# Image means for layer 1's routing on four column tiles, statistics inside the stages, collecting inside the experts' block

## The edit

The change has five parts. (1) The block of statistics is gone: means and variances are computed at the start of the attention, Fourier and image-routing blocks, and the inverse deviations come in four parts of eight tiles, each awaited by the tile that needs it. (2) At the kernel's start the setup block waits for four loads only; the nine others are awaited inside the first attention. PE's waits for scaled weights and for the ones move behind its first transposes. (3) In the route blocks the running sum over tiles is one scan, and the one-hot products exchange their operands: the narrow one-hots are the weights, on four column tiles (two where there are more than 32 expert tiles), and the wide ones move; the result is copied, transposed and summed. (4) In layer 1 the weights are slices of a picker (one column of 1/196 in zeros), the normalised tiles move, on four column tiles that sum as the tiles are normalised; the result is copied, transposed and summed. (5) The collecting runs in the experts' block, after its last tile.

```diff
 # setup
-            for dst, src in weights:
+            for dst, src in soon:               # wqk, wv, qkb, ident
                 sp.dma_start(dst, src).then_inc(weights_in, 16)
-            for dst, src in constants:
-                sp.dma_start(dst, src).then_inc(loaded, 16)
-            sp.wait_ge(loaded, 16 * len(constants))
+            for dst, src in later:              # rel8, onehot, vb, rel4, wo, before, iota, tile_no, codes
+                sp.dma_start(dst, src).then_inc(chip.later, 16)
+            sp.wait_ge(weights_in, 16 * len(soon))
...
-            dve.wait_ge(weights_in, 16 * len(weights))
+            dve.wait_ge(weights_in, 16 * len(soon))
 # statistics: norm_stats() and its block are gone; two helpers, used in route() already, are called in its place
-            pool.tensor_tensor(chip.rstd[:], var[:], chip.mhalf[:], ALU.pow).then_inc(s_rstd, 1)
+def inverse_deviation(chip, pool, var, s_var, s_rstd):
+    pool.wait_ge(s_var, 1)
+    for at in range(0, NT, NT // RSTD_PARTS):
+        part = slice(at, at + NT // RSTD_PARTS)
+        pool.tensor_tensor(chip.rstd[:, part], var[:, part], chip.mhalf[:, part], ALU.pow).then_inc(s_rstd, 1)
 # attention
+            inverse_deviation(chip, pool, var, s_var, s_rstd)
+            if layer == 0:
+                pool.wait_ge(chip.later, chip.all_later)
...
+            mean_and_variance(chip, dve, dif, var, s_step, s_var, 1e-6)
             dve.tensor_scalar(chip.wqk[:, :, C:], chip.wqk[:, :, C:], HD ** -0.5, None, ALU.mult).then_inc(s_weights, 1)
...
+                if t * RSTD_PARTS % NT == 0:
+                    dve.wait_ge(s_rstd, t * RSTD_PARTS // NT + 1)
                 ins = dve.tensor_scalar(xn[:, j], chip.res[:, t], chip.mean[:, t:t + 1], chip.rstd[:, t:t + 1], ALU.subtract, ALU.mult)
...
-            pe.wait_ge(s_weights, 3)
-            pe.wait_ge(s_ones, 1)
             def fill(c, n):
                 kind, a, b = fills[n]
+                if c == 0 and n == 2 * DUOS:
+                    pe.wait_ge(s_weights, 3)
+                if c == 0 and n == 4 * DUOS:
+                    pe.wait_ge(s_ones, 1)
+                    if layer == 0:
+                        pe.wait_ge(chip.later, chip.all_later)
 # route
+    WIDE = 32 if n_tiles <= 32 else 64
+    PARTS = P // WIDE
...
-                    ins = pe.matmul(banks[:, MAP, 0:n_tiles], oh_row[:, g % 2, j], oh_tile[:, g % 2, j],
-                                    start=g == 0 and j == 0, stop=g == GROUPS - 1 and j == PICKS_G - 1)
+                    q = j % PARTS * WIDE
+                    ins = pe.matmul(banks[q:q + WIDE, MAP, 0:P], oh_tile[:, g % 2, j], oh_row[:, g % 2, j],
+                                    start=g == 0 and j < PARTS, stop=g == GROUPS - 1 and j >= PICKS_G - PARTS)
                 ins.then_inc(s_map, 1)
+            pe.wait_ge(s_by_tile, 1)
+            pe.transpose(banks[:, MAP_TURNED, 0:P], by_tile[:], chip.ident[:]).then_inc(s_map, 1)
...
+            step(dve.tensor_tensor_scan(sofar[:].rearrange("p e t -> p (e t)"), fresh[:].rearrange("p e t -> p (e t)"),
+                                        shares[:].rearrange("p e t -> p (e t)"), 0.0, ALU.mult, ALU.add))
...
-            while shift < NT:
-                dve.tensor_copy(b[:, 0:shift], a[:, 0:shift])
-                step(dve.tensor_tensor(b[:, shift:], a[:, shift:], a[:, 0:NT - shift], ALU.add))
-                a, b, shift = b, a, 2 * shift
...
+            dve.tensor_copy(by_tile[:], banks[:, MAP, 0:P]).then_inc(s_by_tile, 1)
+            dve.wait_ge(s_map, GROUPS + 1)
+            step(dve.tensor_reduce(code[:], banks[:, MAP_TURNED, 0:P].rearrange("p (q n) -> p n q", q=PARTS)[:, 0:n_tiles], AX.X, ALU.add))
 # route_images
-            pe.wait_ge(s_xn, NT // 4)
+            for k in range(NT // 4):
+                pe.wait_ge(s_xn, k + 1)
+                for q in range(4):
+                    b = (4 * k + q) // 2
+                    ins = pe.matmul(parts[q * GROUP:(q + 1) * GROUP, 0:C], picker[:, GROUP - 1 - b:2 * GROUP - 1 - b], xn[:, 4 * k + q],
+                                    start=k == 0, stop=k == NT // 4 - 1)
+            ins.then_inc(s_sum, 1)
+            pe.wait_ge(s_copied, 1)
             for kt in range(2):
-                for b in range(B):
-                    for h in range(2):
-                        ins = pe.matmul(means[:, kt, b:b + 1], xn[:, 2 * b + h, kt * KC:(kt + 1) * KC], chip.share[0:T, 0:1],
-                                        start=h == 0, stop=h == 1)
-            ins.then_inc(s_sum, 1)
+                ins = pe.transpose(turned[:, kt * P:(kt + 1) * P], partly[:, kt * KC:(kt + 1) * KC], chip.ident[:])
+            ins.then_inc(s_turned, 1)
...
-            with dve.Fori(0, NT // 4) as g:
-                for j in range(4):
...
+            for t in range(NT):
+                if t * RSTD_PARTS % NT == 0:
+                    dve.wait_ge(s_rstd, t * RSTD_PARTS // NT + 1)
+                ins = dve.tensor_scalar(xn[:, t], chip.res[:, t], chip.mean[:, t:t + 1], chip.rstd[:, t:t + 1], ALU.subtract, ALU.mult)
+                if t % 4 == 3:
+                    ins.then_inc(s_xn, 1)
             dve.wait_ge(s_sum, 1)
+            dve.tensor_copy(partly[:], parts[:, 0:C]).then_inc(s_copied, 1)
+            dve.wait_ge(s_turned, 1)
+            dve.tensor_reduce(means[:], turned[:, 0:2 * P].rearrange("p (k q b) -> p k b q", k=2, q=4), AX.X, ALU.add).then_inc(s_means, 1)
 # run_experts, SP (ACT, DVE and POOL take over the rest of collect() in the same way)
+            for k, (t, n) in enumerate(todo):
+                if k == 0:
+                    sp.wait_ge(s_out, 16 * n_tiles)
+                if k >= DEPTH:
+                    sp.wait_ge(s_summed, k - DEPTH + 1)
+                first = 1 + n * B * HW + t * T
+                sp.dma_start(got[:, k % DEPTH], chip.rows_out[first:first + PER * T, :].rearrange("(t p) c -> p t c", p=T)).then_inc(s_back[k % DEPTH], 16)
```

More of the change, by code:

```diff
@@ L72, in __init__ @@
         self.sems = []
+        self.later, self.all_later = nc.alloc_semaphore("later_weights_in"), 0
         def sb(name, shape, dt=F32):
@@ L178, in setup @@
     x_in = [chip.sem(f"stream_in{k}") for k in range(PARTS)]
-    loaded, zeroed, cleared, taken = (chip.sem(n) for n in ("loaded", "zeroed", "cleared", "stats_taken"))
+    zeroed, cleared, taken = (chip.sem(n) for n in ("zeroed", "cleared", "stats_taken"))
     lora_loaded, weights_in, product, added = (chip.sem(n) for n in ("lora_loaded", "weights_in", "lora_product", "lora_added"))
-    weights = mixer_loads(chip, 0)
-    constants = [(chip.ident[:], d["ident"]), (chip.onehot[:], d["onehot"]), (chip.before[:], d["before"]),
-                 (chip.iota[:], d["iota"]), (chip.tile_no[:], d["tile_no"]), (chip.codes[:], d["codes"])]
+    soon = [(chip.wqk[:], d["L0_wqk"]), (chip.wv[:], d["L0_wv"]), (chip.qkb[:], d["L0_qkb"]), (chip.ident[:], d["ident"])]
+    later = [(chip.rel8[:], d["L0_rel8"]), (chip.onehot[:], d["onehot"]), (chip.vb[:], d["L0_vb"]), (chip.rel4[:], d["L0_rel4"]), (chip.wo[:], d["L0_wo"]),
+             (chip.before[:], d["before"]), (chip.iota[:], d["iota"]), (chip.tile_no[:], d["tile_no"]), (chip.codes[:], d["codes"])]
+    chip.all_later = 16 * len(later)
     with ExitStack() as ctx:
@@ new lines, in mean_and_variance @@
+def mean_and_variance(chip, dve, dif, var, s_step, s_var, eps):
+    even, odd = (lambda k: chip.stats[:, :, k]), (lambda k: chip.stats[:, :, 3 + k])
+    dve.tensor_tensor(chip.mean[:], even(1), odd(1), ALU.add)
+    dve.tensor_tensor(var[:], even(2), odd(2), ALU.add)
+    dve.tensor_tensor(dif[:], even(1), odd(1), ALU.subtract).then_inc(s_step, 1)
+    dve.wait_ge(s_step, 1)
+    dve.tensor_scalar(chip.mean[:], chip.mean[:], 0.5, None, ALU.mult)
+    dve.tensor_scalar(var[:], var[:], 1.0 / C, eps, ALU.mult, ALU.add)
+    dve.tensor_tensor(dif[:], dif[:], dif[:], ALU.mult).then_inc(s_step, 1)
+    dve.wait_ge(s_step, 2)
+    dve.scalar_tensor_tensor(out=var[:], in0=dif[:], scalar=0.25, in1=var[:], op0=ALU.mult, op1=ALU.add).then_inc(s_var, 1)
@@ L317, in attention @@
     s_last_inv = sem("last_sums_inverted")
+    s_step, s_var, s_rstd = sem("stats_step"), sem("variance"), sem("rstd")
     with ExitStack() as ctx:
@@ L321, in sb @@
             return ctx.enter_context(nc.sbuf_tensor(f"{name}_a{layer}", shape, dt))
+        dif, var = sb("dif", [T, NT]), sb("var", [T, NT])
         xn = sb("xn", [T, CTILES, C])
@@ L575, in _ @@
                             scale(c - 1, PAIRS - 1, (n - slots_01) // 2)
+                if c == 0 and layer == 0:
+                    dve.wait_ge(chip.later, chip.all_later)
                 for s in range(AHEAD):
@@ L797, in _ @@
                 project(tail_banks[2 * g], tail_banks[2 * g + 1], g, range(PAIRS), s_last)
[L800 to L819, removed]
 def route(chip, layer, experts, picks, xn, ex):
@@ L838, in route @@
     GROUPS = picks * NT // PICKS_G
+    WIDE = 32 if n_tiles <= 32 else 64
+    PARTS = P // WIDE
```

(112 more changed lines are left out.)

25 lines of the change are left out of this document (12 added, 13 removed).

## What the kernel has to compute

```python
x = x + _L0_conv_ref(_ln_c(x), ...)          # attention with relative positions
t = t + _L0_ffn_ref(_ln_t(t), ...)           # 8 experts, top 1, per token
x = x + _L1_conv_ref(_ln_c(x), ...)          # Fourier mixer
t = t + _L1_ffn_ref(_ln_t(t), ...)           # 3 experts, one per image
x = x + _L2_conv_ref(_ln_c(x), ...)          # attention
t = t + _L2_ffn_ref(_ln_t(t), ...)           # 8 experts, top 2, per token
x = x + _L3_conv_ref(_ln_c(x), ...)          # attention
t = t + _L3_ffn_ref(_ln_t(t), ...)           # 8 experts, top 2, per token

def _L1_ffn_ref(x, Wg, W1, b1, W2, b2):
    scores = jax.nn.softmax(jnp.mean(x, axis=1) @ Wg.T, axis=-1)   # mean over an image's tokens
    _, idx = jax.lax.top_k(scores, 1)
    ...
    h = gelu(einsum('bth,ehf->betf', x, W1) + b1)
    y = einsum('betf,efh->beth', h, W2) + b2
    return einsum('beth,be->bth', y, scores * one_hot(idx, E))
```

## The kernel as it stood

| | |
|---|---|
| time, median of 3 runs | 2495.07 us (2474.26 to 2516.26) |
| time of the profiled execution | 2476.72 us, its span 2474.9 us |
| PE / PEld busy | 2088.6 us (84%) / 1796.9 us (73%) |
| DVE busy | 1047.8 us (42%) |
| ACT / POOL busy | 790.3 us (32%) / 701.8 us (28%) |
| mean granted TensorE clock | 0.901 of full speed |

### Its profile

One profiled execution on the slowest core, in us unless ns is written; L12 is line 12 of the kernel. 1 busy time (PEld: TensorE's weight loads), 2 busy tenths in 40 slices (PEclk: granted clock), 3 DMA queues, 4 the chain that ended last, 5 costly groups with the idle time before them and its releaser, 6 DMA issues. The chain is left out here.

```text
span 2474.9 us, 48421 instructions
## 1 busy us (share of the span) xinstructions
PE 2088.6 (84%) x17720; PEld 1796.9 (73%) x17721; DVE 1047.8 (42%) x2446; ACT 790.3 (32%) x1414; POOL 701.8 (28%) x1005
## 2 busy tenths in 40 slices
PE   3999996897594996999987899981999996899992
PEld 2776875897474995767765899980776865799992
DVE  4554555221553333654556222215464556422222
ACT  0251331443210331341431344433143251133334
POOL 2243232342000002242322334331143141343341
PEclk9999995999795997999995899995999996699996
DMA  3322116111102200322206211112232126111114
GB/s 107 53 47 48 34 32 206 36 38 38 43 0 80 78 8 4 52 47 46 50 23 198 91 38 40 39 33 78 40 55 44 24 48 179 41 40 40 38 40 126
DMA packets 64312, 142.38 MB, mean 58 GB/s; under 512 B 23957, under 2 KB 48393, under 8 KB 62888
## 3 DMA queue, kind: packets, MB, share of 16 engines
q0 software_dynamic: 36448, 75.22, 13.6%
q1 hardware_dynamic: 27720, 65.17, 8.8%
HBM read 83.92 MB, written 25.07 MB: 44 GB/s over the span
## 5 line engine op out<-in xcount | busy, mean ns | idle before, releaser
L1261 PE MATMUL pH_f<-xT_f,own_f 96*128 96x128 f32 (+3 forms) x3840 | 486.5, 283 | 2.2 <-DVE xT_f L1332 2.2
L1261 PEld LDWEIGHTS pH_f<-xT_f,own_f 96*128 96x128 f32 (+1 forms) x3840 | 470.5, 194 | 3.9 <-DVE xT_f L1332 3.8
L1271 PE MATMUL pY_f<-w,hT_f 128*128 (+1 forms) x2112 | 370.1, 326 | 3.2 <-DVE y_f L1344 2.3
L525 DVE TENSOR_REDUCE nm_a<-banks_a 98x2 f32<-98x392 f32 x576 | 298.8, 560 | 171.9 <-PE banks_a L669 171.7
L1271 PEld LDWEIGHTS pY_f<-w,hT_f 128*128 128x128 f32 (+1 forms) x2112 | 339.9, 185 | 4.5 <-issue 4.4
L473 ACT ACTIVATE pr_a<-banks_a 98x784 f32<-98x784 f32 x288 | 235.6, 819 | 280.2 <-PE banks_a L712 178.2
L1310 ACT ACTIVATE hT_f<-pH_f 128x384 f32<-128x384 f32 (+1 forms) x336 | 165.3, 492 | 472.9 <-PE pH_f L1261 472.9
L669 PE MATMUL banks_a<-ka_a,qa_a 48*98 48x196 f32 x2304 | 253.7, 338 | 12.8 <-DVE nm_a L525 12.4
L1234 POOL DMA_INDIRECT expert_rows_out<-y_f,dst x144 | 142.2, 987 | 427.4 <-DVE y_f L1344 417.6
L696 PE MATMUL banks_a<-qa_a,ka_a 49*98 49x196 f32 x2304 | 229.6, 335 | 5.5 <-ACT pr_a L473 4.2
L669 PEld LDWEIGHTS banks_a<-ka_a,qa_a 48*98 48x98 f32 x2304 | 178.6, 161 | 65.8 <-DVE nm_a L525 50.3
(11 more groups left out here) (201 smaller groups left out, 2498.1 us busy)
## 6 DMA issues: line engine op xcount, KB each, us to landing
w<-in_L_w_dram SPq DMA_DIRECT2D x6, 4608.0 KB
qa_a<-bias_a POOLq DMA_DIRECT2D x144, 98.0 KB, 4.1
rows_c<-expert_rows_out SPq DMA_DIRECT2D x40, 294.0 KB
qa_a<-qk_a POOLq DMA_DIRECT2D x72, 98.0 KB, 3.8
ka_a<-qk_a POOLq DMA_DIRECT2D x72, 98.0 KB, 4.4
expert_rows_in<-xn POOLq DMA_DIRECT2D x12, 588.0 KB, 29.5
inv_a<-inverses POOLq DMA_DIRECT2D x132, 52.1 KB, 2.1
rel<-in_L_rel_dram SPq DMA_DIRECT2D x3, 1792.0 KB
```

Of the source, the lines that this page charges most:

```text
L525: dve.tensor_reduce(nm[:, g % 2, hh, j], banks[0:T, score_bank(u, hh), 0:DUO].rearrange("p (t k) -> p t k", t=2), AX.X, ALU.max, negate=Tr ...
L1261: ins = pe.matmul(pH[:, k % 2, g, j * rows:(j + 1) * rows], own[0:kk, k % 2, kt, f:f + P], xT[0:kk, k % 2, kt], start=kt == 0, stop=kt == 1)
L1271: ins = pe.matmul(pY[:, t * C:(t + 1) * C], hT[:, k % 2, j, t * r:(t + 1) * r], w2[:, bass.ds(e * (KF * C) + j * C, C)], start=j == 0, sto ...
```

## A guess before measuring

PE bounds the kernel as a whole, but the change acts where PE idles or does serial small work. Terms of 21, 25, 26 and 12 us sum to 84 us off 2495 us; with some given back, 2414 us, between 2375 and 2447.

## Measured

New time over old: 0.9636, so faster.

The changed kernel took 2399.69 us (median of four executions, 2388.05 to 2409.95). The kernel before, timed beside it, took 2497.79 us (2474.26 to 2516.26). The ratio is 0.9636, with a 95% interval of 0.9547 to 0.9725: faster by 2.7 to 4.5%. The profiled execution has a span of 2393.2 us, 81.7 us less than the 2474.9 us before.

The account below looks back on a forecast made before the run.

Parts of the forecast that it names:

- That PE is idle or does small serial work where the change acts: Between sublayers, where nothing overlaps: time taken off these chains should come off the end.
- The start, 8 us: Kernel start: the first weights wait 7.97 us for loads needed later; about 8 us go.
- The image routing, 21 us: Layer 1: PE sums behind the normalising, some 3 us remain, 4 us less wait on inverse deviations; 21 us off.
- The collecting, 12 us: After the experts: scatter's landing and read-back stay, the block change of some 4 us goes three times; 12 us.
- The table of the route blocks, 19 us (5, 7 and 7): Route blocks: narrow weights leave DVE and the round trip pacing; some 5 us less in layer 0, about 7 in layers 2, 3.
- The scan: Route blocks of layers 0, 2 and 3: the scan saves 2 us each.
- The attentions' statistics, 16.5 us: Three attentions: a quarter of the inverse deviations before the first tile, no PE wait for the ones; some 5.5 us each.
- Some given back in pacing and clock: Whole kernel: some of the 84 us sum is lost again to pacing and clock, giving the forecast 2414 us.
- The strongest way to the other side, 2455 us: Table round-trip bound, starts bound by loads and cold code: image means' 21 us plus some 20 saved; within 2%: 0.11.

## Review

### Why the prediction was right, and which of its steps missed

No single part carries the outcome. What the change takes off the short chains between the sublayers comes off the end: the stretches that it touches fell by 86.9 us and the span by 81.7 us. The two largest causes are the collecting and the image routing. With the collecting put back into a block of its own the kernel took 2434.99 us instead of 2399.69, and its stretch is worth 26.1 us, of which the drain of POOL's queue at the end of the experts' block is 23.7 us. The image routing lost 23.6 us, and the old image means alone put 18.2 us of that back. The start (9.1 us), the attentions' and the Fourier mixer's statistics (14.6 us) and the route blocks (13.5 us) make the rest. The start, the statistics inside the blocks and the scan were not put back by themselves; their shares are read from the traces before and after.

The prediction forecast 84 us off, and 2414 us with some of it given back; measured were 2399.69 us, 98.1 us below the kernel timed beside it. That the sum is so close is in part luck: the collecting, the image routing and the start gave 14.1, 2.6 and 1.1 us more than forecast, the tables, the attentions and the scan 10.3, 3.8 and 1.2 us less.

- That PE is idle or does small serial work where the change acts, so that time there counts in full: nearly so, by the 86.9 and 81.7 us.
- The start, 8 us: 9.1 us. The first weights no longer wait for loads needed later.
- The image routing, 21 us: 23.6 us. PE sums behind the normalising; the copy, transposes and sum that remain took 1.6 us up to the product (743.32 to 744.89 us), not 3. The overlap alone would have given 8.1 us, since PE needs 20.64 us for the old products wherever they stand; the exchanged operands on four column tiles gave another 10.0 us.
- The collecting, 12 us: 26.1 us, the largest miss. The prediction took "the block change, some 4 us" for what would go. What went is above all POOL's drain at the end of the experts' block, 5.28 us in layer 0 and 9.20 us in layers 2 and 3; some 2.4 us in all are left for the three block changes. The drain came between the last scatter and the first read-back; now the read-back is issued ahead of it and it runs beside the collecting. VectorE's idle time of 14.65 us before the first addition was quoted, but not taken apart, and only layer 0 was looked at, where the drain is shortest.
- The table of the route blocks, 19 us (5, 7 and 7): 8.7 us. The prediction named the round trip over DVE, POOL and PE as what would pace it, which was right, and mis-sized what that leaves: PE's busy time in the three tables fell by 32.8 us, but with two buffers the round trip takes 25.8 us for 16 groups where PE's old products set a pace of 29.2 us. A run with a third buffer took 26.6 us for the table of layer 2, against 30.2 us with the change and 32.7 us before. The scan gave 4.8 us of 6.
- The attentions' statistics, 16.5 us: 12.7 us, 8.8 us in layer 0 (3.0 and 3.3 us in two other runs with the same attention) but 2.0 and 1.9 us in layers 2 and 3. The prediction had PE wait in layer 0 until 38.95 us for the ones; these were set at 37.76 us, and what PE waited for were the first four normalised tiles, which ended at 38.81 us. They were late because the first three took 1.06 to 1.54 us each, beside POOL's three copies of one-hot rows. With the change the collision grew in layers 2 and 3: some tiles ran beside the inverse deviations and some beside the copies, and 16 tiles took 11.5 us instead of 7.4. While a copy runs (1.5 us), a tile's normalising (0.37 us by itself) does not end before it. With the copies held back until the tiles were normalised, 16 tiles took 4.7 us and each of the two attentions began its products 6.8 us sooner. The prediction saw the time that falls away, not what the normalising collides with. The page SBUF — State Buffer of the Trainium skill, under SBUF: two separate sides, tells of a pair of ports that GpSimd shares with some of VectorE's instructions (those in a two-port mode, or with two SBUF inputs against a GpSimd instruction that reads SBUF) as a lock held for a whole instruction, so that the other "fully blocks". The trace agrees beside the copies, where one tile ended with each copy; beside the inverse deviations, also POOL's, two tiles were held up in layers 2 and 3, and the first tiles in layer 0, at 0.38 us each, were not.
- Some given back in pacing and clock: about 5 us in sum. In layer 0's experts 14.8 us passed from the first hidden product to the first result, 11.2 us before, at a granted clock of 0.56 against 0.79. That this follows from the change is not shown: of six traces with the same table three took 14.8 us and three 11.3 to 11.5 us.
- The strongest way to the other side, 2455 us, in which starts and tables give nearly nothing: the tables came nearest to it. Of the starts, the Fourier mixer's now ends its wait with an arriving load (3.99 us, where it waited 5.90 us for the block's end before). That cold code bound a start, no run shows.

### What to carry to other kernels

Look at what the queues do at a block's end, not only at the engines' busy rows: work that must follow a long drain is worth issuing ahead of it, in the block that the drain closes. When a stage is let start sooner, check which work of the other engines it now runs beside, above all POOL beside VectorE. And before counting on a narrower product, take the round trip between the engines that feed it; a buffer more may be worth more than the product.

### What the runs showed of the hardware

POOL's drain at the end of a block with indirect DMAs took 5.28 us after 32 tiles (a gather and a scatter each) and 9.20 us after 56, some 0.16 us a tile, the same in layers 0 and 2 of every run. In layer 1's experts, for which POOL moves no rows, it took 0.04 us. In the attentions, whose POOL issues direct DMAs, it took 9.36 us, but ended 13 us or more ahead of the block's end, so that nothing waited for it. At the end of layer 3 in the kernel after, where POOL stores the output between the last scatter and the drain, it took 1.5 us. What it does in that time no run here shows. VectorE's two-input comparison of 98 x 256 elements took 0.42 us, and 0.83 us beside POOL's product of the same size. The granted clock in the first 11 to 15 us of layer 0's experts was 0.56 in three traces and 0.76 to 0.78 in three others, with the same program there.
